# Graph attention and expert layer: layer norm one tile per step, one pair's weights a step earlier, x split a step earlier, normed x stored in halves

**Profiler page.** One profiled execution on the slowest core, in us unless ns is written; L12 is line 12 of the kernel. 1 busy time (PEld: TensorE's weight loads), 2 busy tenths in 40 slices (PEclk: granted clock), 3 DMA queues, 4 the chain that ended last, 5 costly groups with the idle time before them and its releaser, 6 DMA issues.

```text
span 2352.3 us, 48535 instructions
## 1 busy us (share of the span) xinstructions
PE 2185.0 (93%) x14496; PEld 1696.0 (72%) x14496; DVE 1702.4 (72%) x4296; ACT 1639.9 (70%) x3876; POOL 1744.0 (74%) x3196
## 2 busy tenths in 40 slices
PE   5779999999999999999999999999999999998864
PEld 3557777777777777777777777777777777776653
DVE  4576858677686867768685867768686876868468
ACT  3676767676776767677676767777676766767357
POOL 3778878787777878777787878777787877778124
PEclk8989999999999999999999999999999999999987
DMA  5896584756657484665657475665748466564877
GB/s 180 270 292 213 149 250 135 245 160 191 194 158 226 142 259 135 206 189 184 196 148 253 132 242 162 192 193 158 227 142 264 131 202 190 184 188 144 323 284 288
DMA packets 212900, 471.60 MB, mean 200 GB/s; under 512 B 40800, under 2 KB 48992, under 8 KB 205856
## 3 DMA queue, kind: packets, MB, share of 16 engines
q1 hardware_dynamic: 211872, 467.45, 64.6%
q10 hardware_dynamic: 768, 1.05, 0.2%
HBM read 269.11 MB, written 65.01 MB: 142 GB/s over the span
## 4 chain that ended last, share of the span: by engine, by line
PE 58%; DVE 13%; POOL 10%; issue 8%; ACT 3%; DMA 3%; SPq 3%; ACTq 0%; DVEq 0%; POOLq 0%
PE t_bank L396 12%; PE p_bank L294 10%; PE p_bank L296 10%; PE p_bank L295 10%; PE o_bank L417 7%; PE s_bank L374 6%; POOL fold L793 5%; POOL fold L795 3%; DVE att L598 3%; SPq L824 2%; POOL fold L800 2%; DMA x_kept<-x 2%; PE o_bank L340 1%; DVE x L755 1%; ACT att L491 1%
## 5 line engine op out<-in xcount | busy, mean ns | idle before, releaser
L793 POOL TENSOR_TENSOR fold<-att 128x256 f32<-128x256 f32 x1024 | 766.4, 748 | 327.7 <-DVE nmax L598 224.0
L598 DVE CUSTOM_DVE_ANT_0 att<-s_bank,adj_t 128x512 f32<-128x512 f32 x1024 | 693.1, 683 | 347.7 <-PE s_bank L374 346.7
L491 ACT ACTIVATE att<-att,nmax 128x512 f32<-128x512 f32 x1024 | 738.5, 722 | 169.3 <-POOL fold L793 160.0
L558 ACT ACTIVATE pt<-t_bank 128x512 f32<-128x512 f32 x832 | 491.9, 597 | 329.5 <-PE o_bank L417 231.5
L396 PEld LDWEIGHTS t_bank<-ident,att 128*128 128x128 f32 x4096 | 503.6, 142 | 191.6 <-issue 64.3
L396 PE MATMUL t_bank<-ident,att 128*128 128x128 f32 x4096 | 629.4, 277 | 12.1 <-ACT pt L558 7.8
L795 POOL TENSOR_TENSOR fold<-fold 128x128 f32<-128x128 f32 x1024 | 497.9, 486 | 80.3
L374 PE MATMUL s_bank<-k_stack,q_stack 128*128 128x512 f32 x1024 | 497.1, 486 | 56.1 <-DVE nmax L598 47.2
L800 POOL TENSOR_TENSOR fold<-fold 128x64 f32<-128x64 f32 x1024 | 356.2, 348 | 80.2
L374 PEld LDWEIGHTS s_bank<-k_stack,q_stack 128*128 128x128 f32 x1024 | 197.5, 193 | 77.7 <-DVE nmax L598 62.3
L417 PE MATMUL o_bank<-pt,v 128*32 128x256 f32 x4096 | 248.6, 383 | 3.6 <-issue 1.9
(11 more groups left out here) (371 smaller groups left out, 3656.4 us busy)
## 6 DMA issues: line engine op xcount, KB each, us to landing
q_stack<-qk_t SPq DMA_DIRECT2D x1024, 64.0 KB, 3.7
k_stack<-qk_t SPq DMA_DIRECT2D x1008, 64.0 KB, 2.0
qk_w<-qk_split SPq DMA_DIRECT2D x121, 512.0 KB, 5.3
slot_a<-expert_split SPq DMA_DIRECT2D x16, 2048.0 KB, 8.1
slot_b<-vo_split SPq DMA_DIRECT2D x15, 2048.0 KB, 8.2
slot_a<-vo_split SPq DMA_DIRECT2D x15, 2048.0 KB, 9.6
stage<-in_xT SPq DMA_DIRECT2D x16, 1024.0 KB, 5.6
adj_t<-in_adj SPq DMA_DIRECT2D x64, 256.0 KB, 8.3
```

Of the source, the lines that this page charges most:

```text
L491: eng.activation(att[:, u % 4, j, :], att[:, u % 4, j, :], ACT.Exp, bias=nmax[:, u % 4, j:j + 1], scale=-1.0, accum_out=rsum[:, u % 4, j:j ...
L558: eng.activation(pt[:, j, :, (u % 2) * P:(u % 2 + 1) * P], t_bank[r % 2][:, :].rearrange("p (m n) -> p m n", m=NT), ACT.Copy).then_inc(act ...
L598: eng.tensor_tensor_reduce(out=att[:, u % 4, j, :], in0=s_bank[r % 2][:, :], in1=adj_t[:, t, :], scale=-2.0, scalar=3.0e38, op0=ALU.add, o ...
L793: eng.tensor_tensor(fold1[:, :], a[:, 0:256], a[:, 256:512], ALU.add).then_inc(pool_fold1, 1)
```

**Timings so far.**

| What | Value |
| --- | --- |
| Median of three runs | 2356.05 us |
| The profiled execution, its own time | 2354.1 us |
| Its span in the profile | 2352.3 us |
| PE busy | 2185.0 us (93%) |
| PEld busy | 1696.0 us (72%) |
| DVE busy | 1702.4 us (72%) |
| ACT busy | 1639.9 us (70%) |
| POOL busy | 1744.0 us (74%) |
| DMA queues' share of 16 engines | 65% |
| Chain of waits, by engine | PE 58%, DVE 13%, POOL 10%, issue 8%, ACT 3%, DMA 3%, SPq 3% |

**Task.**

```python
# attention, 16 heads of 32
q, k, v = x @ Wq.T, x @ Wk.T, x @ Wv.T
a = q @ k.T * 512 ** -0.5 + 2 * adj          # per head
p = softmax(where(any(a != 0), a, -inf));  p = where(isnan(p), 0, p)
x = layernorm(x + (p @ v) @ Wo.T)
# one of four experts per graph
top1 = argmax(x.mean(nodes) @ router_w + router_b)
out = adj @ (x @ expert_w[top1])
y = relu(batchnorm_per_expert(out) * gamma + beta)
x = layernorm(x + y)
```

**Change tried.** Layer norm's four tiles are normalized one per step (slot 6's last step to slot 7's third) where they went in two pairs (slot 6's last step and slot 7's first). The softmax weights of the fourth pair are formed in slot 6's third step, not its last. The fourth tile of the next graph's x is split in slot 6's first step along with the third, not in the second. The normed x goes to DRAM in two DMAs of two tiles, each with its own semaphore, and each half of the low parts waits for its own half of the store.

```diff
-XT_AT = {(5, 2): 0, (5, 3): 1, (6, 0): 2, (6, 1): 3}
+XT_AT = {(5, 2): (0,), (5, 3): (1,), (6, 0): (2, 3)}
+NORM_AT = {(6, 3): 0, (7, 0): 1, (7, 1): 2, (7, 2): 3}
...
-        st_x1 = sem("st_x1"); st_mixed = sem("st_mixed")
+        st_x1 = [sem(f"st_x1_{i}") for i in range(2)]; st_mixed = sem("st_mixed")
...
-                    t = XT_AT[u, j]
-                    wait(eng, act_xt, b, DT, DT + t + 1)
-                    dve_low(eng, xt[:, 1, t, :], stage[:, t, :], xt[:, 0, t, :]).then_inc(dve_xt, 1)
+                    for t in XT_AT[u, j]:
+                        wait(eng, act_xt, b, DT, DT + t + 1)
+                        dve_low(eng, xt[:, 1, t, :], stage[:, t, :], xt[:, 0, t, :]).then_inc(dve_xt, 1)
...
-                if j == 3 and u >= 0 and u % 2 == 0 and attends:
+                if j == (2 if u == 6 else 3) and u >= 0 and u % 2 == 0 and attends:
                     dve_weights(eng, b, u // 2)
...
-                if (u, j) in ((6, 3), (7, 0)) and has_prev:
-                    for t in (0, 1) if j == 3 else (2, 3):
-                        eng.tensor_scalar(x1_home(b)[:, t, :], x1_home(b)[:, t, :], ln_mv[:, t, 0:1], ln_rstd[:, t:t + 1],
-                                          ALU.subtract, ALU.mult).then_inc(dve_x1, 1)
+                if (u, j) in NORM_AT and has_prev:
+                    t = NORM_AT[u, j]
+                    eng.tensor_scalar(x1_home(b)[:, t, :], x1_home(b)[:, t, :], ln_mv[:, t, 0:1], ln_rstd[:, t:t + 1],
+                                      ALU.subtract, ALU.mult).then_inc(dve_x1, 1)
                 if u == 8 and j in (0, 1) and has_prev:
                     if j == 0:
                         wait(eng, act_hi["X"], b, NT, 0)
                         if b < B:
-                            wait(eng, st_x1, b, 16, 0)
+                            wait(eng, st_x1[0], b, 16, 0)
                         else:
                             wait(eng, pe["pv"], b, PAIRS, 0)
+                    elif b < B:
+                        wait(eng, st_x1[1], b, 16, 0)
...
             if u == 7 and has_prev and attends:
-                wait(eng, dve_x1, b, NT, 0)
-                eng.dma_start(dram(x1_dram, b, -1).rearrange("t p n -> p t n"), x1[:, :, :]).then_inc(st_x1, 16)
+                for t in (0, 2):
+                    wait(eng, dve_x1, b, NT, t + 2 - NT)
+                    eng.dma_start(dram(x1_dram, b, -1)[t:t + 2].rearrange("t p n -> p t n"),
+                                  x1[:, t:t + 2, :]).then_inc(st_x1[t // 2], 16)
```

More of the change, by code:

```diff
@@ L541, in act_slot @@
                 if (u, j) in XT_AT and has_next:
-                    t = XT_AT[u, j]
[L543 to L547, removed]
+                    for t in XT_AT[u, j]:
+                        if t == 0:
+                            wait(eng, pe["K"], b, GROUPS, GROUPS)
+                            wait(eng, pe["Q"], b, GROUPS, GROUPS)
+                            wait(eng, ld_xt, b, 16, 32)
+                        eng.activation(xt[:, 0, t, :], stage[:, t, :], ACT.Copy).then_inc(act_xt, 1)
                 r = HG * u + j
@@ L1087, in _ @@
             graphs(sp, sp_slot, in_first=late_weights)
-            sp.wait_ge(st_x1, 16 * (B - 1))
+            sp.wait_ge(st_x1[0], 16 * (B - 1))
+            sp.wait_ge(st_x1[1], 16 * (B - 1))
             sp.wait_ge(st_mixed, 16 * DT * (B - 1))
```

**Predicted.** TensorE was taken to bound most of a graph, but VectorE slots 6 and 7; of 0.7 us sooner scores, 0.45 us a graph times 15 gave about 7 us, hence 2349 us, between 2341 and 2356.

**Effect.** About level: a run takes 0.33% less time than it did.

The changed kernel takes 2349.35 us (median of seven runs, 2348.25 to 2350.89) against 2356.96 us of the kernel before (seven runs, 2354.02 to 2359.97): a ratio of 0.9967, with a 95% interval of 0.9956 to 0.9979. It is faster by 7.6 us, and by 4.9 to 10.4 us within the interval. The profiled executions differ by 5.3 us in span (2352.3 and 2347.0 us).

The account below looks back on a forecast made before the run.

Parts of the forecast that it names:

- a move that was put at nothing: Slots 6 and 7: moving the weights and one tile's split earlier, said only to shift VectorE's queue; no gain counted.
- the one that was counted: Slot 7: fourth norm tile placed behind the third step's logits; scores start 0.7 us sooner, 0.45 us a graph taken.
- VectorE bounds slots 6 and 7, and the scores wait for its logits.: Slots 6 and 7: VectorE runs without a gap; scores stand 2.4 us in three waits for logits queued behind it.
- Moving the weights and one tile's split earlier only shifts the queue.: Slots 6 and 7: no gain from these moves, since VectorE is full there.
- The fourth norm tile behind the logits brings 0.7 us.: Slot 7, third step: logits come ahead of the fourth norm tile, so the scores should start 0.7 us sooner.
- ScalarE's late copy of the fourth tile leaves slot 8's closing matmuls 0.35 to 0.6 us.: Slot 8's closing matmuls: ScalarE copies the fourth tile only once normed, so they gain 0.35 to 0.6 us, not 0.7.
- the term that was taken: Up to slot 8's closing matmuls: of scores 0.7 us sooner, 0.45 us a graph was taken as gain.
- The feared opposite: Late fourth norm tile holds ScalarE; closing matmuls 0.3 us later a graph, second store late: 2360.5 us; slower, chance 0.11.
- The split store takes VectorE's 0.8 us wait for the store away, without which the sums would be held.: Behind the closing matmuls: halves remove VectorE's 0.8 us wait; otherwise the low parts would hold TensorE at the sums.

**Why the prediction was right on the time, and where its steps were not.**

The prediction said 2349 us, from 0.45 us a graph times 15; measured were 2349.35 us and a gain of 7.6 us. That the total came out is luck: the gain on VectorE's side was 1.25 us a graph and not 0.45, a move that was put at nothing was worth almost as much as the one that was counted, and an engine that was not in the sum took 0.97 us back.

**VectorE bounds slots 6 and 7, and the scores wait for its logits.** This held. The scores' wait fell from 2.4 to 0.5 us in the eighth graph, and the time from slot 6's closing matmuls to slot 8's fell from 17.56 to 16.31 us on average.

**"Moving the weights and one tile's split earlier only shifts the queue."** This failed. With both put back and the rest of the change kept, the stretch from slot 6's to slot 8's closing matmuls was 16.80 us, so they are worth 0.49 us of it. VectorE's order does not change its arithmetic, but it changes what an operation meets. In the kernel before the weights started just behind a fold of GpSimd, as the timelines of DVE and POOL show:

```profile
1192.07 0.99 DVE L626 TENSOR_TENSOR weight<-rsum,small 128x256 f32<-128x256 f32 x1
```

```profile
1192.05 0.73 POOL L793 TENSOR_TENSOR fold<-att 128x256 f32<-128x256 f32 x1
```

The fold ends at 1192.78 and the weights at 1193.06, 0.28 us later. After the change they start at 1189.42, when a fold that began at 1189.33 and took 0.32 us has 0.23 us to go, and take 0.52 us: again about 0.28 us past its end. In 125 of the 128 times that the kernel before forms weights, and 126 of 128 after, the duration is what the running fold had left plus 0.27 to 0.29 us. The Trainium skill, SBUF — State Buffer, section Who interferes with whom, says that a VectorE instruction with two SBUF inputs and a GpSimd instruction that reads SBUF take turns on a shared port, and that the second is blocked until the first is through; the trace agrees, with those 0.28 us. The norm tiles, which read one 128x512 tile, vary alike: after the change they take 0.54 us with at most 0.2 us of a fold left and 0.74 us with 0.46 us left, and before it the second and fourth took 0.68 and 0.96 us with 0.39 and 0.67 us left.

**The fourth norm tile behind the logits brings 0.7 us.** Its size was about right: with the norms back in pairs the stretch was 16.87 us, so the spread is worth 0.56 us. But the reason given, the order behind the logits, is not shown. The four norms occupied VectorE for 2.68 us with the pairs back and 2.04 us after, so their shorter operations alone are as large as the gain. With the norms spread and weights and split put back they took 2.63 us. No run separates the order from the durations.

**ScalarE's late copy of the fourth tile leaves slot 8's closing matmuls 0.35 to 0.6 us.** The wait came (0.4 us for the last turned tile, 0.4 us for another), but the matmuls came 1.25 us earlier, because VectorE's whole stretch had shortened by more than the term that was taken. The feared opposite, closing matmuls 0.3 us later than before, did not come.

**The split store takes VectorE's 0.8 us wait for the store away, without which the sums would be held.** The wait went. Put into the kernel before alone, the halves are worth nothing (ratio 0.9995, 0.9985 to 1.0004), because a wait for scores then takes the place of the wait for the store. With the norms spread they are needed: one whole store then made the kernel 2394.48 us, as VectorE waited 3.4 us a graph for it.

**What was missing: GpSimd.** Its folds of the logits (three additions a tile, down to 64 columns) run almost without a gap from slot 5 to slot 10, and totals, exponentials and, through them, the router and slot 10's closing matmuls hang on them. The chain of waits after the change, 1181.6 to 1210 us, holds nothing but folds and the time to issue them:

```profile
by line: POOL fold L796 36.9%; POOL fold L798 28.7%; POOL fold L803 21.4%; issue 12.8%; POOLq L189 1.1%
```

From slot 6's to slot 10's closing matmuls (mean of 13 graphs), folds are 25.2 us of that chain after the change and none of it before. With either part of the change put back they are 3.8 us. The timeline of POOL after:

```profile
1197.62 0.73 POOL L796 TENSOR_TENSOR fold<-att 128x256 f32<-128x256 f32 x1
1198.42 0.86 POOL L798 TENSOR_TENSOR fold<-fold 128x128 f32<-128x128 f32 x1
1199.37 0.65 POOL L803 TENSOR_TENSOR fold<-fold 128x64 f32<-128x64 f32 x1
1200.16 0.73 POOL L796 TENSOR_TENSOR fold<-att 128x256 f32<-128x256 f32 x1
1200.97 0.46 POOL L798 TENSOR_TENSOR fold<-fold 128x128 f32<-128x128 f32 x1
1201.51 0.32 POOL L803 TENSOR_TENSOR fold<-fold 128x64 f32<-128x64 f32 x1
```

and VectorE's operations around it, of which the totals wait for the fold that ends at 1201.83:

```profile
1198.29 1.55 DVE L653 TENSOR_TENSOR x<-x,x1t 128x512 fp32r<-128x512 f32 x2
...
1201.86 0.42 DVE L614 TENSOR_REDUCE total<-fold 128x4 f32<-128x256 f32 x1 [0.41 <-POOL fold L803]
```

The second and third steps of a fold take 0.46 and 0.32 us when nothing is beside them, and 0.86 and 0.65 us beside the low parts of x1. Counting 15 folds, start to start, from the second of slot 6 (median of 13 graphs, from the timelines), GpSimd needs 29.71 us before, 29.52 us after, 29.08 us with the norms in pairs and 29.04 us with weights and split put back. Measured from slot 6's closing matmuls, slot 10's come 0.13, 0.58 and 0.69 us earlier than before by the same medians (0.28, 0.69 and 0.79 us by the means of all 15), nearly the same differences. So VectorE's faster slots 6 and 7 count only as far as GpSimd's folds move up: 1.25 us were won there and 0.97 us given back in slots 8 and 9. Making 8 folds of each graph shorter, by leaving out most of one of their steps, removed the loss: the stretch from slot 8's to slot 10's closing matmuls fell from 17.26 to 15.91 us and the kernel to 2328.67 us. That GpSimd's folds set the end of this stretch after the change is therefore shown. The full change costs GpSimd some 0.45 us more a graph than either part of it. The traces show where: the steps of the 15 folds add up to 24.89 us after, and to 24.45 and 24.41 us with norms or weights and split put back, while the gaps ahead of the folds add up to 2.2 us in all three. So the folds do not wait longer, their steps take longer; among others, second steps of folds beside single norm tiles take 0.72 and 0.60 us where they take 0.46 us alone. Which of VectorE's operations matter most in this was not isolated by a run.

**The main cause.** The kernel is 7.6 us faster because the stretch between slot 6's and slot 8's closing matmuls, in which VectorE hardly idles, became 1.25 us shorter a graph. VectorE's norms and weights take 1.38 us less there, as they meet less of GpSimd's folds, and the split of x 0.22 us more. The norms' new places are worth 0.56 us of the 1.25 and the weights' and split's 0.49 us, each measured by putting it back; the two overlap, as the norms with the halved store alone won 0.76 us and weights and split with it 0.69 us. The halved store is a condition. The kernel is not faster by more because the folds of GpSimd became what slot 10's closing matmuls wait for, and 0.97 us was lost again in slots 8 and 9. The remaining 0.28 us make 4.2 us in 15 graphs. The two profiled spans differ by 5.3 us, of which 0.8 us lie ahead of the first such graph; the rest of the 7.6 us is within the scatter of the runs.

**What to carry to other kernels.**

Before an engine's queue is reordered, follow the neighbour that runs without gaps: here GpSimd, 74% busy over the whole kernel and not on the chain of this stretch before, decided how much of a 1.25 us gain was kept. A wait that vanishes when its owner is moved forward and comes back at another place points to a cause further up: with the scale moved ahead of the totals the sums no longer waited, the scores waited instead, and the stretch stayed at 17.28 us. Parts of a change should be timed apart: here either reordering with the halved store was worth 14 to 15 us, and both together 7.6 us.

**What the runs showed of the hardware.**

VectorE's operation on two SBUF operands does not have one duration here: the softmax weights, always of one shape, mostly took 0.51 to 0.52, 0.65 or 0.99 us, which is what was left of GpSimd's running fold plus 0.28 us. GpSimd pays in turn: the steps of a fold grew from 0.46 to 0.86 us and from 0.32 to 0.65 us beside VectorE's low parts.
